# Sweep rows stored without padding in a four-block convolution kernel

**Profile.** One profiled execution on the slowest core, in us unless ns is written; L12 is line 12 of the kernel. 1 busy time (PEld: TensorE's weight loads), 2 busy tenths in 40 slices (PEclk: granted clock), 3 DMA queues, 4 the chain that ended last, 5 costly groups with the idle time before them and its releaser, 6 DMA issues. The chain is left out here.

```text
span 2576.9 us, 115913 instructions
## 1 busy us (share of the span) xinstructions
PE 2483.8 (96%) x46044; PEld 2388.2 (93%) x46044; DVE 1794.6 (70%) x5625; ACT 1222.0 (47%) x2611; POOL 337.8 (13%) x461
## 2 busy tenths in 40 slices
PE   1899999999999999999899999999999999998999
PEld 1299999999999999999899999999999999998983
DVE  7966666666666666677666666666666666777996
ACT  0766663222233333377666652222333333576977
POOL 1520000000000000065100000000000000544445
PEclk9999999999999999999999999999999999998999
DMA  7710001222450000097600002222800000350006
GB/s 273 215 52 0 0 0 42 61 61 61 92 52 0 0 3 2 0 261 163 192 9 0 0 23 61 61 60 62 102 0 0 0 0 0 90 139 1 4 4 262
DMA packets 324012, 155.09 MB, mean 60 GB/s; under 512 B 155473, under 2 KB 319826, under 8 KB 319826
## 3 DMA queue, kind: packets, MB, share of 16 engines
q1 hardware_dynamic: 321600, 153.41, 23.2%
q10 hardware_dynamic: 2322, 0.53, 0.1%
HBM read 70.00 MB, written 50.33 MB: 47 GB/s over the span
## 5 line engine op out<-in xcount | busy, mean ns | idle before, releaser
L962 PE MATMUL banks<-x_row,w_taps 128*64 128x124 f32 (+2 forms) x40640 | 2200.5, 270 | 6.0 <-DVE x_row L1222 4.1
L962 PEld LDWEIGHTS banks<-x_row,w_taps 128*64 128x64 f32 x40640 | 2198.6, 135 | 7.9 <-issue 5.2
L1231 DVE SCALAR_TENSOR_TENSOR x_row<-banks,sweep_nbias,biased_row 128x128 f32<-128x128 f32 x2032 | 713.9, 351 | 714.3 <-PE banks L962 689.3
L709 ACT ACTIVATE biased_row<-state,sweep_bias 128x256 f32 (+1 forms) x762 | 512.8, 673 | 1041.1 <-DVE state L1234 606.8
L705 ACT ACTIVATE biased_row<-state,aff,gn_a 128x64 f32 (+1 forms) x1016 | 364.4, 429 | 184.0 <-DVE state L1240 181.1
L1234 DVE SCALAR_TENSOR_TENSOR state<-banks,sweep_nbias,biased_row 128x128 f32 (+1 forms) x1016 | 444.4, 437 | 0.0
L593 POOL TENSOR_TENSOR state<-state,stripe_a 128x256 f32<-128x256 f32 x96 | 66.8, 734 | 1982.8 <-DVE state L1234 1962.5
L1240 DVE SCALAR_TENSOR_TENSOR state<-banks,sweep_nbias,biased_row 128x64 f32 (+1 forms) x1016 | 237.3, 275 | 0.1
L1240 DVE SCALAR_TENSOR_TENSOR turn_ring<-banks,sweep_nbias,biased_row 128x64 f32<-128x64 f32 x1016 | 237.3, 276 | 0.0
L1020 PE MATMUL banks<-stripe_b,state 64*64 64x112 f32 x2048 | 91.2, 317 | 0.0
L1020 PEld LDWEIGHTS banks<-stripe_b,state 64*64 64x64 f32 x2048 | 81.6, 246 | 9.8 <-issue 9.8
(11 more groups left out here) (151 smaller groups left out, 940.7 us busy)
## 6 DMA issues: line engine op xcount, KB each, us to landing
state<-turn_ring SPq DMA_DIRECT2D x512, 64.0 KB, 1.9
resid<-state SPq DMA_DIRECT2D x94, 256.0 KB, 3.8
state<-x_in SPq DMA_DIRECT2D x16, 1024.0 KB, 20.8
stripe_a<-resid SPq DMA_DIRECT2D x32, 512.0 KB, 5.2
stripe_b<-resid SPq DMA_DIRECT2D x32, 512.0 KB, 5.6
out_y<-state SPq DMA_DIRECT2D x16, 1024.0 KB, 4.0
res<-resid SPq DMA_DIRECT2D x32, 256.0 KB, 7.2
resid<-state SPq DMA_DIRECT2D x16, 512.0 KB, 6.8
```

Source lines behind the costliest of these rows:

```text
L709: nc.scalar.activation(as_cells(n, biased_row[:, k, :, :]), cells(n, slice(0, B), i, k, g), ACT.Identity, bias=sweep_bias[:, n:n + 1]).the ...
L962: last = nc.tensor.matmul(out_ps[blk, :, lo:hi], w_taps[:, n % 2, s, blk], x_row[c][src][:, :, s + lo:s + hi], start=at == 0, stop=at == T ...
L1231: nc.vector.scalar_tensor_tensor(x_row[c][par][:, :, 2:2 + HALF], ps, nb, br, ALU.max, ALU.add).then_inc(row_ready[c], 1)
```

**Starting point.**

| what | before |
|---|---|
| time, median of 3 runs | 2578.13 us (2578.02 to 2580.16) |
| span of the profiled execution | 2576.9 us |
| TensorE matmuls busy | 2483.8 us (96%) |
| VectorE busy | 1794.6 us (70%) |
| ScalarE busy | 1222.0 us (47%) |
| sweep products, first to last start | 131.7 to 2354.5 us |

**Task.**

```python
def step(prev, row):
    new = row + jax.nn.relu(_conv1d(prev, w, b))   # 9 taps, 64 channels to 64, zeros beyond the edges
    return (new, new)
_, rest = jax.lax.scan(step, rows[0], rows[1:])

x = x + _L0_conv_ref(_gn(x), ...)      # group norm, two 1x1 products
x = x + _L1_conv_ref(_gn(x), ...)      # four sweeps, with a bias
x = x + _L2_conv_ref(_gn(x), ...)      # four sweeps, without one
x = x + _L3_conv_ref(_gn(x), ...)      # linear attention and two 1x1 products
```

**Change tried.** The four `x_row` tiles lose two elements at each end of each image's row. A row is 64 elements instead of 68, its columns start at element 0 instead of 2, and the reads and writes are moved by two elements. The tile as a whole shrinks from 544 to 512 bytes a partition.

```diff
-    PADDED = HALF + 4
...
-        x_row = [[sb(f"x_row{c}{k}", [P, 2, PADDED]) for k in range(2)] for c in range(2)]
+        x_row = [[sb(f"x_row{c}{k}", [P, 2, HALF]) for k in range(2)] for c in range(2)]
...
-                        last = nc.scalar.activation(x_row[b // 2][0][:, b % 2, 2:2 + HALF].rearrange("p (g w) -> p g w", g=2),
+                        last = nc.scalar.activation(x_row[b // 2][0][:, b % 2, :].rearrange("p (g w) -> p g w", g=2),
...
-                        last = nc.tensor.matmul(out_ps[blk, :, lo:hi], w_taps[:, n % 2, s, blk], x_row[c][src][:, :, s + lo:s + hi],
+                        last = nc.tensor.matmul(out_ps[blk, :, lo:hi], w_taps[:, n % 2, s, blk], x_row[c][src][:, :, s + lo - EDGE:s + hi - EDGE],
...
-                        nc.vector.tensor_copy(x_row[c][0][:, :, 2:2 + HALF], cells(n, slice(2 * c, 2 * c + 2), 0, 0, 0)).then_inc(row_ready[c], 1)
+                        nc.vector.tensor_copy(x_row[c][0][:], cells(n, slice(2 * c, 2 * c + 2), 0, 0, 0)).then_inc(row_ready[c], 1)
...
-                    nc.vector.scalar_tensor_tensor(x_row[c][par][:, :, 2:2 + HALF], ps, nb, br,
+                    nc.vector.scalar_tensor_tensor(x_row[c][par][:], ps, nb, br,
                                                    ALU.max, ALU.add).then_inc(row_ready[c], 1)
```

**Outcome.** Run time went down by 0.69%.

The kernel takes 2561.67 us after the change (median of 4 runs, 2559.61 to 2563.08), against 2578.77 us before in the same comparison: 17.1 us less, ratio 0.9931 with a 95% interval of 0.9917 to 0.9945.

What follows compares the result with a forecast made beforehand. The prediction took TensorE's products to bound the sweeps. It put VectorE's part at 0 and TensorE's part at 0, for a forecast of 2578 us, range 2563 to 2584.

Steps and rivals of the forecast that it cites:

- The bound: In the eight sweeps, TensorE bounds the kernel: its products are busy 2200.5 us of the 2576.9 us span.
- VectorE's part: VectorE's 351 ns row write in each step: 0 on the path, as VectorE idles 351 ns per write.
- The step that failed: TensorE's reads in the sweeps: nothing in the records shows a cost that hangs on where a read starts.
- the 0 for TensorE: TensorE's products in the sweeps: the moved read addresses change their time by 0.
- The faster one: TensorE's records: evenly starting rows save 0.42 ns in each of 40640, 17 us, giving 2561 us; chance of faster 0.25.
- The slower one: Reads from even addresses meet VectorE's neighbouring-row writes more often, a column's time per record, 2595 us; chance of slower 0.14.

**Why the prediction was wrong.**

**The bound was right.** The forecast said that TensorE's products bound the sweeps and that VectorE has room. The products are busy from one step to the next, and what they became quicker by is what the kernel became quicker by: 19.6 us of busy time, 17.1 us of the median.

**VectorE's part was right.** Its write of the new row was put at 0 on the path. That write takes 351 ns before and after.

**The step that failed** is the sentence that nothing in the trace shows a cost that hangs on where a read starts, and the 0 for TensorE that follows from it. Where the rows start is the whole effect. With the rows moved to element 0 and nothing else (same tile, same distance of 68 elements, same addresses behind it) the kernel took 2561.89 us, the changed kernel 2561.67, the old one 2578.77.

**The main cause:** a product's read of a row costs by the aligned 16-byte blocks of four elements that it reaches into, once there are enough of them. A step makes five products of the row, shifted by one element each (taps 0 to 4). With rows starting at element 2, the three middle taps reached into 17 blocks a row where 16 hold the columns, 24 extra blocks a step, and a step took 1080.1 ns; without them it takes 1071.8 ns, and 8.3 ns over 2032 steps is 16.9 us. With the rows at element 1 or 3 there are also 24 extra blocks, but in other taps: the kernel took 2578.94 and 2583.07 us, and exactly those taps were slow, 218.2 to 220.9 ns for their four records against 210.0 to 213.3 ns for the taps of the same kernels that stayed within 16 blocks. VectorE's write moved along with the rows in each of these kernels; that the cost is one of the reads is told by which taps are slow. The distance between the rows as such gave nothing: with the rows at element 2 but 128 elements apart it was 2579.06 us.

**What the trace had to offer.** The prediction took the lengths of overlapping records, 268 to 272 ns, for the cost of a read. They hardly move (by 1 ns at most) when the pace does. The pace itself was there: 1.083 us a step in the forecast's own sum, 1080.1 ns by the starts of the records. A step has 628 columns, and the run with fewer of them puts a column at four cycles of 2.4 GHz, 1046.7 ns in all. So some 33 ns a step were not columns, and the prediction did not ask of what they are made. About 25 ns of them remain after the change.

The Trainium skill, "SBUF — State Buffer", section "Specifications (TRN2)", states that SBUF has 16-byte lines, that at least two hits per line are needed for full bandwidth and that each cross to a new line pays a penalty. A count by 16 bytes fits these runs (with the rows at element 1 or 3 just the taps that it names were slow), and the traces agree only in part on the penalty: 12 extra blocks a step (rows adjoining from element 2, or starting at 2 and 68) cost 0 to 1.6 ns, 24 cost 8.3 to 10.1 ns, and the measurement decides.

**The forecast's two alternatives.** The faster one, 2561 us by one column's time saved per record because rows start evenly, had nearly the right size and a cause close to the real one, but was given a chance of 0.25; the range began at 2563 us, 1.3 us above the time. That its size came out is in part luck: it saved 0.42 ns in each of a step's 20 records, while the trace has 10.9 ns saved in the 12 records of the middle taps and 2.5 ns lost in tap 0. The slower one, reads meeting VectorE's writes more often, at 2595 us, did not show: the reads became quicker and the write stayed at 351 ns.

**What stays open** is how the blocks and the columns combine. With one of the two rows on a block boundary (starts at 2 and 68), 12 extra blocks a step are left and the time was 2561.83 us, as if there were none. That one extra block in a read is free and two are not would explain this, but does not fit another run: with 48 columns a row in the four outer taps, two of these taps read 13 blocks in both rows where 12 hold the columns, 16 extra a step, and the median step, 879 ns, is still its columns plus 25.7 ns. An estimate that fits all these kernels within 2 ns a step is the longer of two times: the columns plus 25 ns, or 1.63 ns for each block read (1080.1 ns over the 166 blocks of the five taps, read by 4 records each). It gives the blocks 1061 ns with 12 extra and 859 ns with the fewer columns, in both cases less than the columns take. No run was made to test it. What the 25 ns are made of is open as well; shorter weight loads did not shorten them: with half the weight columns the load took 110 ns instead of 137, and the kernel 2562.27 us.

**What to carry to other kernels.**

Where products follow each other without a gap, compare the pace of the records (their count in a stretch, or their starts) with columns over the clock; a mean length of overlapping records hid 8.3 of 1080.1 ns here. Then count for each read the aligned 16-byte blocks that a row reaches into, and lay rows so that the starts are multiples of 16 bytes; where each row began in the block in which the one before ended, most of the gain was there, too (2564.99 us). Padding that no read needs any longer is worth removing for the start that it forces, not for its bytes.

**What the runs showed of the hardware that was not expected.**

- Extra blocks are not paid one by one: 12 a step cost 0 ns (starts at 2 and 68) or 1.6 ns (rows adjoining from element 2), 24 cost 8.3 to 10.1 ns.
- In the kernels with 24 extra blocks a step, a tap whose two rows both reach into 17 blocks takes about the same 218 to 221 ns for its four records at 124, 126 and 128 columns.
- A step costs about 25 ns beyond its columns, 2.5 ns for each of ten matmuls (25.1 ns at 628 columns x 4 cycles, 25.7 ns at 512 x 4; no run changed the number of matmuls). The Trainium skill, "TensorE: Matmul & The Clock Gate", section "Wait — 56ns, not 53.3ns?", states a fixed cost of about 2.5 ns per matmul at the full clock, and these two runs agree.
- Halving the columns of the weights shortened the load's records from 137 to 110 ns and left the time at 2562.27 us, against 2561.67 us with all of them.
